# A four-layer block chain on eight cores: masks and residual carries as TensorE products, paired weight folds, other load and stage orders

## The diff under test

- Masks are added as products with an identity in bf16, and residuals as products of the identity with X, into the sum in PSUM; the next norm reads PSUM.
- Most norms transpose the centred rows first and multiply by the inverse root afterwards, from a product that spreads it.
- Products of zeros (`warm`) are put into waits of some stages.
- The fold works on two heads at once; for x1 only the down part is folded, and the rest is applied to the queries.
- The latent attention's probabilities are scaled on VectorE before they are turned; weighing gives the turned context, with the last key as a product.
- The similarities' last layer is spread over all partitions, and rows are picked out there, without the way through memory.
- The rotary products go behind the Hadamard FFN's norm on GpSimd; the butterflies are split between VectorE and GpSimd; loads are in another order.
- q3 takes its norm from the variance directly, in halves.

```diff
-RINGS = {"stream": (7, 1024), "fold": (4, 576), "wide": (6, 512)}
+RINGS = {"stream": (7, 1024), "fold": (3, 1408), "wide": (3, 640)}
...
+        if self.spread:
+            v.tensor_scalar(g.ln_ve[:, :], g.ln_mv[:, 1:2], 1e-5, None, ALU.add).then_inc(s["aggr"], 1)
+            v.tensor_scalar(self.xn[:, :], self.src, g.ln_mv[:, 0:1], None, ALU.subtract).then_inc(s["normed"], 1)
+            if self.in_psum:
+                v.tensor_copy(g.X[:, :], self.src).then_inc(g.s["added"], 1)
+            v.wait_ge(s["laid"], self.spreads)
+            v.wait_ge(s["scale"], self.spreads)
+            v.tensor_tensor(g.xnT[:, :, :], g.xnT[:, :, :], g.PS[:, self.sbank, 0:P].unsqueeze(1).to_broadcast([P, 2, P]),
+                            ALU.mult).then_inc(s["ready"], 1)
+            return
...
+            g.warm(pe, self.counts[0], self.bank)
+            pe.wait_ge(s["aggr"], 3 * k + 1)
+            g.warm(pe, self.counts[1], self.bank)
...
+        if self.spread:
+            pe.wait_ge(s["rstd"], k + 1)
+            pe.matmul(g.PS[:, self.sbank, 0:P], g.ln_rs[:, 0:1].to_broadcast([P, P]), g.ident, start=True,
+                      stop=True).then_inc(s["scale"], 1)
...
+    def mask_tensor(self, pe):
+        pe.wait_ge(*self.masked)
+        for n in range(0, self.SW, 512):
+            mm = pe.matmul(self.psS[:, n:n + 512], self.g.identb[:, :], self.mask.unsqueeze(1).to_broadcast([P, 512 // S, S]),
+                           start=not self.late, stop=self.late)
+        if self.late:
...
+        g.carry(pe, self.total, self.kept, self.resid)
+        g.warm(pe, self.idle[1], 0)
...
         v.wait_ge(s["scored"], r + 1)
-        v.tensor_tensor(sc3, self.psS.rearrange("p (h s) -> p h s", s=S),
-                        self.mask.unsqueeze(1).to_broadcast([P, NH, S]), ALU.add).then_inc(s["softmax"], 1)
-        v.wait_ge(s["softmax"], 4 * r + 1)
-        v.tensor_reduce(self.mx, sc3, AXX, ALU.max).then_inc(s["softmax"], 1)
...
-        v.tensor_tensor(g.X[:, :], g.X[:, :], g.PS[:, 5, D:2 * D], ALU.add).then_inc(g.s["added"], 1)
...
-        g.f0.prepare_gpsimd(p, 0)
-        g.f0.prepare_gpsimd(p, 1)
+        self.g.f0.butterfly(p, 1)
...
+        g.f0.butterfly(v, 0)
...
+            at = slice(n, n + width)
+            eng.tensor_tensor(y[:, :, 0, :, at], x[:, :, 0, :, at], x[:, :, 1, :, at], ALU.add).then_inc(s["butterfly"], 1)
+            eng.tensor_tensor(y[:, :, 1, :, at], x[:, :, 0, :, at], x[:, :, 1, :, at], ALU.subtract).then_inc(s["butterfly"], 1)
...
     def gpsimd(self, p):
         self.ln.gpsimd(p)
-        self.prepare_gpsimd(p, 2)
+        self.butterfly(p, 2)
+        self.g.context.rope_keys(p)
+        self.g.context.rope_turned(p)
...
+            if new is not None:
+                mm = self.down_products(pe, ps[:, 0:D], W, 0)
+                for c in range(2):
+                    for r in range(2):
+                        mm = pe.matmul(ps[r * MR:(r + 1) * MR, D:D + MK], W[0:HQ, 640 + (2 * r + c) * MR:640 + (2 * r + c + 1) * MR],
+                                       W[0:HQ, 896 + (2 * r + c) * MK:896 + (2 * r + c + 1) * MK], start=(c == 0), stop=(c == 1))
+            if middle is not None:
+                mm = pe.matmul(ps[:, D + MK:512], g.F[:, middle % 2, :], self.slot[middle][:, 0:2 * DC], start=True, stop=True)
...
-        def c_products(q):
+        def inner_products(q):
...
+            for n in range(0, 4, 2):
+                for half in range(2):
+                    for r in range(2):
+                        at = (4 * q + n + r) * MR
+                        mm = pe.matmul(g.PS[r * MR:(r + 1) * MR, 5 + 2 * (q % 2), n // 2 * P:(n // 2 + 1) * P],
+                                       g.WQ[:, half, at:at + MR], g.rt[:, q % 2, 2 * half, (n + r) * P:(n + r + 1) * P],
+                                       start=(half == 0), stop=(half == 1))
+            mm.then_inc(s["inner"], 1)
+        def latent_products(q):
+            pe.wait_ge(s["inner_kept"], q + 1)
+            for n in range(2):
+                mm = pe.matmul(g.PS[:, 5 + 2 * (q % 2), (2 + n) * P:(3 + n) * P], g.WK[:, 2 * q + n, :],
+                               g.inner[:, q % 2, n * P:(n + 1) * P], start=True, stop=True)
             mm.then_inc(s["cq"], 1)
...
             for r in range(2):
-                h = 4 * (2 * gp + r)
-                mm = pe.matmul(g.PS[:, 2 * (w % 2) + r, 0:LC], g.QT[:, b, h:h + 4, :].rearrange("d n s -> d (n s)"),
-                               g.KVT[:, b, :], start=True, stop=True)
+                at = slice(r * DC, (r + 1) * DC)
+                mm = pe.matmul(g.PS[:, 2 * (w % 2) + r, 0:LC], g.QT[at, b, 4 * gp:4 * gp + 4, :].rearrange("d n s -> d (n s)"),
+                               g.KVT[at, b, :], start=True, stop=True)
...
+            inner_products(2)
             scores(0)
-            c_products(3)
+            g.warm(pe, 2, 4)
+            latent_products(2)
+            g.warm(pe, 4, 4)
+            inner_products(3)
+            g.warm(pe, 3, 4)
+            latent_products(3)
+            g.warm(pe, 2, 4)
         else:
...
+                for r in range(2):
+                    mm = pe.matmul(out[r * DC:(r + 1) * DC, :], g.KVK[:, b, c, :], g.LPT[:, w % 2, 2 * r + c, :], start=False,
+                                   stop=(c == 1))
             mm.then_inc(s["pv"], 1)
-        def turn_back(b):
-            pe.wait_ge(s["cn"], V + b + 1)
-            for gp in range(2):
-                mm = pe.transpose(g.PS[:, 6 + b % 2, 256 + gp * P:256 + (gp + 1) * P],
-                                  g.CN[:, b % 2, 2 * gp:2 * gp + 2, :].rearrange("p r d -> p (r d)"), g.ident)
-            mm.then_inc(s["ct"], 1)
+        scores(1)
         for w in range(8):
...
+        def scale(w):
+            v.wait_ge(s["ex"], U + w + 1)
+            v.reciprocal(g.ri[:, w % 2, 0:2], g.lsm[:, w % 2, 0:2]).then_inc(s["rin"], 1)
+            v.wait_ge(s["rin"], U + w + 1)
+            for r in range(2):
+                ins = v.tensor_scalar(g.Pr[:, w % 2, r, :], g.Pr[:, w % 2, r, :], g.ri[:, w % 2, r:r + 1], None, ALU.mult)
+            ins.then_inc(s["scaled"], 1)
...
-            pe.matmul(g.PS[0:2 * BT, 0, :], g.w["s1w3"][:, b, :], self.g2[:, b % 2, :], start=(b == 0),
-                      stop=(b == BT - 1)).then_inc(s["last"], 1)
+            pe.matmul(g.PS[:, 0, :], self.w3[:, b, :], self.g2[:, b % 2, :],
+                      start=(b == 0), stop=(b == BT - 1)).then_inc(s["last"], 1)
...
-        a.wait_ge(s["sim_kept"], 1)
-        a.dma_start(self.sim[:, :], self.sim8[:, :].rearrange("r (i j) -> r i j", j=S)).then_inc(s["read"], 16)
...
-        v.tensor_scalar(self.sim8[:, :], g.PS[0:2 * BT, 0, :], vec[0:2 * BT, 6:7], None, ALU.add).then_inc(s["sim_kept"], 1)
-        g.a1.spread_values(v)
-        v.wait_ge(s["read"], 16)
+        v.scalar_tensor_tensor(out=self.rows[:, :, :], in0=g.PS[:, 0, :].rearrange("p (i j) -> p i j", j=S), scalar=vec[:, 6:7],
+                               in1=g.pick.unsqueeze(2).to_broadcast([P, 16, S]), op0=ALU.add,
+                               op1=ALU.mult).then_inc(s["sim_kept"], 1)
+        v.wait_ge(s["sim_kept"], 1)
+        v.tensor_reduce(sim[:, :], self.rows[:, :, :].rearrange("p i j -> p j i"), AXX, ALU.add).then_inc(s["ranked"], 1)
...
+FILL = {"a0.gates": ("x1", 0, 1), "f0.start": ("x1", 1, 2), "f0.turned": ("x1", 2, 3), "x1.start": ("x1", 3, 4),
+        "s1.start": ("x3", 0, 2), "a1.scores": ("x3", 2, 3), "x2.start": ("x3", 3, 4), "x2.scores": ("x3", 4, 5),
+        "m2.start": ("x3", 5, 6), "m2.gates": ("x3", 6, 7), "x3.start": ("x3", 7, 10)}
...
+    def carry(self, pe, total, kept, more=None):
+        if kept:
+            pe.wait_ge(self.s["added"], kept)
+        pe.matmul(total, self.ident, self.X[:, :], start=True, stop=False)
+        if more is not None:
...
+    def warm(self, pe, n, bank):
+        for _ in range(n):
+            pe.matmul(self.PS[:, bank, :], self.zeros[:, 0:P], self.zeros[:, :], start=True, stop=True)
...
-    feed.group("f0", [load("f0down"), load("f0vec"), (g.f0row[:, :], ins["f0row"].partition_broadcast(P))])
+    feed.group("f0", [load("f0down"), load("f0vec")])
+    feed.group("x1", [(g.WQ[:, :, :], ins["x1qr"]), (g.WK[:, :, :], ins["x1kr"])])
...
+                for group in ("start", "x0", "x0vo", "f0", "a0"):
                     g.feed.place(group)
```

More of the change, by code:

```diff
@@ L454, in link, with terms @@
             v.wait_ge(s["softplus"], steps[0])
+        def terms(*odd):
+            for k in odd:
+                link(v.tensor_tensor(sp[:, 6, :], sp[:, 6, :], sp[:, 5, :], ALU.mult))
+                link(v.tensor_scalar(sp[:, 6, :], sp[:, 6, :], 1.0 / k, None, ALU.add))
+        if half:
+            terms(7, 5, 3, 1)
+            link(v.tensor_tensor(sp[:, 6, :], sp[:, 6, :], sp[:, 4, :], ALU.mult))
+            link(v.tensor_scalar(sp[:, 2, :], lam, 0.0, -4.0, ALU.max, ALU.mult))
+            link(v.scalar_tensor_tensor(out=sp[:, 7, :], in0=sp[:, 6, :], scalar=-8.0, in1=sp[:, 2, :], op0=ALU.mult,
```

(76 more changed lines are left out.)

691 lines of the change are left out of this document (385 added, 306 removed).

## The computation

```python
x = x + cross_attention(layernorm(x), ctx[:, :32])      # x0: 16 heads, causal
x = x + gated_recurrence(layernorm(x))                  # a0
x = x + hadamard_ffn(layernorm(x))                      # f0: fwht, silu(gate) * up, fwht, down
x = x + latent_attention(layernorm(x), ctx)             # x1: 257 keys, 16 heads
x = x + similarity_attention(layernorm(x))              # s1, a1: norm again, pairwise MLP, top 3, 32 heads
x = x + experts(layernorm(x))                           # f1: 8 experts, top-p
x = x + cross_attention(layernorm(x), ctx[:, :32])      # x2
x = x + normed_memory(layernorm(x))                     # m2
x = x + experts(layernorm(x))                           # f2: 16 experts and a shared one, top 6
x = x + latent_attention(layernorm(x), ctx)             # x3
x = x + grouped_attention(layernorm(x))                 # a3
x = x + quantised_ffn(layernorm(x))                     # q3: ternary weights (layernorm(x) is its residual)

def latent_attention(hidden_q, kv_c):
    q_hk = (hidden_q @ Wq.T).reshape(b, s, H, K)
    q_big = einsum('bshk,hkq->bshq', q_hk, w_kc_q)      # x1: rotated by position; x3: not
    kv_r = rope(kv_c)
    q_r = einsum('bshq,hqr->bhsr', q_big, W_qr)
    k_r = einsum('bld,hdr->bhlr', kv_r, W_kr)
    attn = softmax(einsum('bhsr,bhlr->bhsl', q_r, k_r))
    ctx_c = einsum('bhsl,bld->bhsd', attn, kv_r)
    ctx = einsum('bhsd,hkd->bhsk', ctx_c, w_kc_kv).reshape(b, s, H * K)
    return ctx @ Wo.T
```

## Baseline

| what | us |
|---|---|
| median of 3 runs (lowest, highest) | 426.26 (423.19, 433.63) |
| the profiled execution, its time and span | 423.19, 421.4 |
| busy: TensorE, VectorE, ScalarE, GpSimd | 347.5, 155.2, 137.4, 41.2 |
| start of the addition into X that ends x0 / a0 / f0 | 26.9 / 50.8 / 74.6 |
| the same, x1 / f1 / m2 | 149.3 / 247.5 / 289.6 |
| the same, f2 / x3 / a3 / q3 | 332.0 / 378.0 / 398.7 / 418.8 |
| one addition into X on VectorE | 0.42 |
| xn written by VectorE: median, longest | 0.41, 2.43 |
| wait for the similarities' way through memory (s1) | 4.86 |
| one mask addition on VectorE, 128x512 | 0.69 |

### Its profile

How to read it: one execution, slowest core, us unless ns; L and a number is a source line. 1 busy time by engine, 2 the same in 40 slices (tenths; PEclk the granted TensorE clock), 3 DMA queues, 4 the chain that set the end, 5 groups by cost and what they waited for, 6 DMA issues and landing times.

```text
span 421.4 us, 5007 instructions; the slowest of 8 cores (407.6 to 421.4 us)
## 1 busy us (share of the span) xinstructions
PE 347.5 (82%) x1853; PEld 252.5 (60%) x1854; DVE 155.2 (37%) x341; ACT 137.4 (33%) x368; POOL 41.2 (10%) x46
## 2 busy tenths in 40 slices
PE   1678999899999888967999987885999999965632
PEld 1456669688777761643466565583677887854411
DVE  2712542167222238434131313112973203434335
ACT  1105652313433146131254233140322436620221
POOL 1079440000000020000000000010000000001010
PEclk9858558899755586955999998585899979998956
DMA  7962388571000069500687897300599600000000
GB/s 170 196 148 65 89 252 209 211 203 35 0 2 0 0 243 301 208 2 0 203 276 243 274 280 211 122 0 0 173 278 296 170 17 0 2 0 0 2 0 12
DMA packets 27319, 51.54 MB, mean 122 GB/s; under 512 B 4734, under 2 KB 16736, under 8 KB 26784
## 3 DMA queue, kind: packets, MB, share of 16 engines
q1 hardware_dynamic: 27160, 51.21, 41.1%
q10 hardware_dynamic: 136, 0.02, 0.0%
HBM read 51.07 MB, written 0.13 MB: 121 GB/s over the span
## 4 chain that ended last, share of the span: by engine, by line
PE 69%; DVE 10%; ACT 7%; POOL 4%; DMA 4%; issue 3%; SPq 2%; POOLq 0%; DVEq 0%; ACTq 0%
PE PS L374 35%; PE PS L1171 6%; PE PS L807 4%; DMA w_qrope<-in_w_qrope 3%; PE PS L842 3%; PE PS L705 3%; SPq L77 2%; PE PS L702 2%; PE PS L782 2%; PE PS L712 2%; PE PS L273 2%; PE PS L1164 2%; DVE xn L116 1%; PE PS L1047 1%; ACT x_D L725 1%
## 5 line engine op out<-in xcount | busy, mean ns | idle before, releaser
L374 PE MATMUL PS<-ring_stream,xnT 128*128 128x352 f32 (+1 forms) x136 | 56.0, 560 | 0.0
L374 PEld LDWEIGHTS PS<-ring_stream,xnT 128*128 128x128 f32 x136 | 27.4, 205 | 21.2 <-issue 15.4
L122 POOL TENSOR_TENSOR ln_rstd<-ln_var_eps,consts 128x1 f32<-128x1 f32 x13 | 7.1, 549 | 326.2 <-DVE ln_var_eps L114 326.2
L725 ACT ACTIVATE x_D<-PS 64x128 f32<-64x128 f32 x64 | 17.3, 271 | 41.4 <-PE PS L712 24.5
L1171 PE MATMUL PS<-ring_stream,at_PT 128*128 128x256 f32 (+1 forms) x118 | 28.0, 379 | 0.0
L971 DVE TENSOR_REDUCE la_nmx<-PS 128x2 f32<-128x514 f32 x16 | 11.0, 687 | 40.1 <-PE PS L807 40.1
L1287 DVE SCALAR_TENSOR_TENSOR f_h<-PS,f_p,f_sg 128x176 f32<-128x176 f32 (+1 forms) x24 | 11.7, 515 | 33.7 <-PE PS L374 33.6
L807 PE MATMUL PS<-KVT,la_QT 64*128 64x257 f32 x64 | 22.9, 488 | 0.9 <-ACT la_QT L900 0.7
L1171 PEld LDWEIGHTS PS<-ring_stream,at_PT 128*128 128x128 f32 (+1 forms) x118 | 21.3, 190 | 2.3
L374 PE MATMUL PS<-KVK,at_PT 128*128 128x64 f32 x128 | 22.6, 339 | 0.0
L374 PEld LDWEIGHTS PS<-KVK,at_PT 128*128 128x128 f32 x128 | 22.4, 263 | 0.1
(11 more groups left out here) (297 smaller groups left out, 595.3 us busy)
## 6 DMA issues: line engine op xcount, KB each, us to landing
ring_stream<-in_f1stream SPq DMA_DIRECT2D x24, 512.0 KB, 5.1
ring_stream<-in_f2stream SPq DMA_DIRECT2D x18, 352.0 KB, 4.2
ring_stream<-in_x1wide SPq DMA_DIRECT2D x8, 448.0 KB, 7.5
ring_stream<-in_f2stream SPq DMA_DIRECT2D x9, 384.0 KB, 4.6
ring_fold<-in_x1down SPq DMA_DIRECT2D x16, 160.0 KB, 3.6
ring_fold<-in_x3down SPq DMA_DIRECT2D x16, 160.0 KB, 4.9
ring_stream<-in_f0stream SPq DMA_DIRECT2D x4, 512.0 KB, 7.3
ring_wide<-in_x3wide SPq DMA_DIRECT2D x16, 128.0 KB, 3.7
```

The source lines that it names most:

```text
L374: mm = pe.matmul(out, lhsT, rhs, start=(n == 0), stop=(n == len(pairs) - 1))
L725: a.activation(self.Dm[at:at + DC, new // 2, h * P:(h + 1) * P], ps[h * DC:(h + 1) * DC, self.AT_D:self.AT_D + P], ACT.Copy)
```

## Measured

Faster: a run takes 16.2% less time than it did.

The changed kernel takes 358.98 us (median; 351.3 to 396.44) beside 424.11 us of the kernel before on the same chip (419.58 to 433.63). The ratio is 0.8377, with a 95% interval of 0.8327 to 0.8427, which is 69 us off 424. The forecast was 370 us, in a range of 352 to 390.

A forecast was written before the change was run, and what follows sets the result against it. It saw TensorE busy for 82% of the span, much at about half clock, and elsewhere chained short hops between engines at twelve stage edges. Savings less 2 us added made 54 off 426, so 372; forecast 370 us, range 352 to 390.

The forecast's parts named there:

- Rotary products and their load off the early chain: Second norm, held by GpSimd's rotary products behind a load: moving both later takes about 9 us off.
- The clock of the first latent loop: First latent attention: rounds of 4.66 us become like the later 2.48 if the clock holds; 17 us possible, 13 counted.
- Fold in pairs: Fold's narrow products, 21.1 us: pairing heads and dropping half of these steps saves 8 us, as some filled waits.
- Similarities without the way through memory: Similarity read-back of 4.86 us becomes two vector operations, saving 4 us.
- Stage edges: Twelve stages lose an addition and hop, the norm its GpSimd wait, attention its mask pass: about 1.3 us each, 16 us.
- Last stage: Last stage of the kernel: its shorter chain gives 3 us.
- The latent loops lose their add, scale and turn-back: Loops of the latent attentions: dropping these operations saves 3 us more.
- Against it: Zero products, vector scaling in the loop and extra latent products: 2 us of added chain.
- The experts at the low clock: Expert stages, 55 us: an idler TensorE runs them at low clock, about 428 us; slower by over 2% had chance 0.02.

## Afterwards

### Why the prediction held, and where its sum went wrong

The forecast time, 370 us, lay above the measured 359 us but within its range. In part that is luck: terms that were too large (the clock term, the stage edges) and terms that were too small (fold, similarities, loops) cancelled. Three terms were read on one core, 6, and at each of these places it was not like most of the others. The failing steps are named below.

**The main cause.** The gain of 69 us (0.8377 of 424.11) is work of TensorE and waits taken off one chain that runs through twelve stages, on a TensorE whose clock falls behind waits and also inside the long fold by heads. On core 0 TensorE's busy time fell by 36.6 us while the span fell by 60.6. Almost half of the 69 us is shown by undoing: with four parts put back together the kernel took 386.1 us, or 0.9133 of the kernel before, so these hold 32 us. One at a time they are worth 14.5 us (head pairs in the second latent attention's fold; ratio 0.8719 without), 10.1 us (the late rotary products; 0.8616 without), 9.3 us (similarities kept on the chip; 0.8596 without) and 6.2 us (masks and sums as products; 0.8524 without). Each cost is such a ratio less 0.8377, since the runs were on different chips. The other 37 us are placed by stage, and no run undid them alone.

- *Rotary products and their load off the early chain, 9 us:* right in size. Put back, they cost 10.1 us, and the stage behind went from 11.6 to 19.6 us (21.0 in the kernel before). But a norm finished only by 39.5 us was core 6 alone; on the other seven its writing began at 32.5 to 34.0 us.
- *The clock of the first latent loop, 13 us, "if the zero products and the shorter vector chain hold the clock up":* this step failed. The loop at 4.66 us a round was read on core 6, and only two of eight cores ran so, at a clock of 0.50; on the other six a round took 2.49 us, on core 0 at a clock of 1.00, and the stage 60.7 us, not 74.7. Over the whole span these two had 0.792 and the six 0.809 or more. Of the 21 other executions of that kernel whose clocks are on record, eight have every core at 0.808 or more, and they took 417.6 to 423.7 us; so the low loop is hardly part of every execution, though no trace shows their loops. Nor do the zeros hold anything up in the changed kernel's loop: without them its clock on core 0 is 1.00 as well, and the kernel takes 355.8 us, at the same ratio of 0.837. The shorter vector chain is not shown either, as the loop's rounds are products of TensorE one behind the other in both kernels. What the zeros gave in the kernel before, about 11.7 us (412.4 us with them), shows in other stages: x2 fell by 2.6 us and m2, the memory stage, by 5.9.
- *Fold in pairs, 8 us:* right mechanism, mis-sized. By heads again, the fold cost 14.5 us. Ahead of x3 it held the chain for 15.4 us by heads and 5.5 us in pairs. The long one also lost the clock halfway (0.51), and the queries' 32 products right behind it ran at 5.78 us instead of 3.84. In the kernel before that fold took about 12.5 us, so a part of the 14.5 may be that run's own.
- *Similarities without the way through memory, 4 us:* mis-sized; put back, that way cost 9.3 us. The 4.86 us were read on core 6, while on six of the others the transfer took 5.49 to 9.10 us on the chain. Put back into the changed kernel it took 7.70 us on core 0 and up to 9.48 on the others, and on core 0 the products behind the wait ran at 1.94 us for eight instead of 1.08.
- *Stage edges, 1.3 us in twelve places, 16 us:* too large. Masks and sums together are worth 6.2 us, and the scaling behind the transposes shows no gain (354.8 us without it, ratio 0.8363). f1, whose edges were changed alike, went from 55.3 to 55.1 us.
- *Last stage, 3 us:* it fell by 5.0 us, of which the zeros have about 1.2.
- *The latent loops lose their add, scale and turn-back, 3 us:* too small, and the mechanism was another. In x3 the clock is 1.00 in both kernels and the loop's rounds are products throughout, so an addition or a scaling on VectorE was not what they lost. The scores' four products fell from 1.06 to 0.63 us: their two groups of heads now lie on the two halves of the partitions, 64 each, and read as running side by side; no run undid this. A round took 2.49 us, every second one 2.71 with the turn-back, and takes 2.03 now. Over eight rounds that is an estimated 4.6 us; x1's rounds became as short.
- *Against it, 2 us:* nothing of it can be told from the spread: without the zeros x1 takes 50.5 us, with them 50.9 to 53.8 in different runs.
- *The experts at the low clock, the way to 428 us:* it did not come. f1 is 55.1 us and f2 41.5, against 55.3 and 43.3. Nor does its sum give 428: 55 us stretched by 4.66 to 2.48 are 48 us more, which on 372 makes 420.

The chain on core 0 of the kernel before shows the transfer at the similarities, the 32 products behind the fold, and a round of the loop in x3 (scores, turning, weighing, the next scores):

```profile
152.54 8.20 DMA s_sim<-s_sim
...
333.53 5.88 PE PS L374 x32
...
345.45 1.06 PE PS L807 x4
...
347.10 0.84 PE PS L374 x8
347.94 1.06 PE PS L807 x4
```

A round of the changed kernel on core 0, also in x3, with the last key's products (L1005) added:

```profile
302.28 0.64 PE PS L952 x4
302.92 0.59 PE PS L995 x4
303.50 0.22 PE PS L1005 x2
303.73 0.59 PE PS L1009 x8
304.31 0.64 PE PS L952 x4
```

The Trainium skill, page "TensorE: Matmul & The Clock Gate", section "HAM oscillation — how this bites in real kernels", describes short bursts of products between waits for loads that each start at the lower clock, and advises an order of the loop that does a whole run of products before it waits. The kernel before agrees in kind around its memory stage: from 244 to 260 us the clock of core 0 is 0.50, with short bursts between waits of 0.5 to 1.7 us, here for other engines. The memory's gates show the price, by the mean duration of their 32 products before and in the changed kernel without zeros:

```profile
L374 PE MATMUL PS<-m_xp,w_m2gate 128*128 128x128 f32 x32 | 6.6, 400 | 0.5 <-ACT m_xp L1354 0.5
```

```profile
L441 PE MATMUL PS<-m_xp,w_m2gate 128*128 128x128 f32 x32 | 3.8, 278 | 0.5 <-ACT m_xp L1506 0.5
```

The same products take 400 ns before and 278 ns after. The fold by heads does not fit that description: its clock fell with TensorE busy for 3.74 of 3.74 us.

**Left open.** What the 37 us are is read from the traces alone. By stage medians between the kernel with the four parts undone and the kernel before, x1 has 9 us, m2 5.4, q3 4.8, x3 4.4, a3 4.3, f0 2.9 and x2 2.2; x0 and s1 with a1 go 5 us the other way, and all twelve stages together make 30 us. Whether m2 is shorter by its shorter waits or by the fold in pairs ahead of it, why the fold's clock fell under full use, and why only two cores ran the first loop at the low clock, was not settled.

### What to carry to other kernels

Count a removed wait twice: once for itself, and once for the products behind it that then run at the full clock (the similarity transfer of 7.70 us cost a stage 10.7 us). Before pricing a place from one core, look at it on the others: here one core had the late norm, the slow loop and the short transfer, and most of the others had none of them. Before naming what a shorter loop loses, see what its round consists of: here products alone. Products of zeros helped where the clock fell (11.7 us in the kernel before) and brought nothing that could be measured in the changed one (the same ratio with and without them, with an interval of 5 us).

### What the runs showed of the hardware that was not expected

- The mean granted clock is a poor guide to time: without zeros the cores have 0.898 to 0.915, with them cores 0 to 5 have 0.932 to 0.950, at the same ratio to the kernel before (0.8374 and 0.8377). In the last stage, where VectorE is busy for 10.8 us and TensorE for less, the zeros lift it from 0.57 to 1.00 and gain 1.2 us.
- The clock can fall while TensorE is busy throughout: in the fold by heads it went from 1.00 to 0.51 at about 288.6 us, with no idle time for 3.7 us before and 11.5 us after. The same fold steps took 0.48 us before and 0.83 us after the fall. It can also stay low: in the first latent loop of the kernel before, core 5 had 0.50 from 108.9 to 133.0 us with TensorE busy for all of these 24.1 us, while core 0 had 1.00 in the same loop.
- A slower clock is carried on: 32 products of the next stage took 5.78 us behind the long fold (clock 0.64) and 3.84 behind the short one (1.00).
- Four products that read 64 partitions each took 1.06 us with all of them on one half of the partitions, and 0.63 us spread over both halves, at a clock of 1.00 and with the same shapes.
